# Per-block orders of issue on TensorE, ScalarE and VectorE in a six-layer Mamba kernel

## What was changed

The three loops over blocks now carry one list for each sort of block. No operation is added, dropped or resized; no buffer or bank changes. What moves, by `k % 4` (n = k + 1):

- PE: where block n is of kind 1 (`k % 4` of 1 and 2), `decays(k, 7)` goes ahead of `turn_x(k, 3)` and `project_out(k, 0)`. For 3 the three are `project_out`, `decays`, `turn_x`. For 0 as before (`turn_x`, `project_out`, `decays`).
- ACT: for 0, `inverse_root(k, 0)` and `square_second(k)` go ahead of `exps(k, 7)`. For 0 and 1, `square_x(n + 1, 0)` goes behind both `silu_z` and the table load after them. For 2 and 3 as before.
- DVE: `gate_y(k, 0)` ahead of `weigh(k, 3)` for 0 and 3; `h_of(n, 1)` ahead of `gate_y(k, 0)` for 1; `add_skip(k, 1)` ahead of `bias_dt(n)` for 0, 2 and 3; `add_skip(k, 2)` ahead of the third tap for 0 and 2; `norm_out(k, 1)` ahead of `rows_of_cum(n)` for 2 and 3. In block 0 alone, `weigh(0, 1)` ahead of `h_of(1, 0)`.

The lines that move, each as in the lists of its sort:

```diff
 # PE, k % 4 in (1, 2)
+decays(k, 7)
 turn_x(k, 3)
 project_out(k, 0)
-decays(k, 7)
 mix_states(k, 4)
 sum_dt(n)
 project_raw(n)
 # PE, k % 4 == 3
-turn_x(k, 3)
 project_out(k, 0)
 decays(k, 7)
+turn_x(k, 3)
 # ACT, k % 4 == 0
 softplus(n)
-exps(k, 7)
 inverse_root(k, 0)
 square_second(k)
+exps(k, 7)
 scale_x(n)
 # ACT, k % 4 in (0, 1)
 silu_bc(n)
-square_x(n + 1, 0)
 silu_z(n, 0)
 silu_z(n, 1)
 act.preload_act_table_set("natural_log_exp_and_others")
+square_x(n + 1, 0)
 # DVE, k % 4 in (0, 3)
+gate_y(k, 0)
 weigh(k, 3)
-gate_y(k, 0)
 h_of(n, 1)
 # DVE, k % 4 == 1
 weigh(k, 3)
+h_of(n, 1)
 gate_y(k, 0)
-h_of(n, 1)
 # DVE, k % 4 in (0, 2, 3)
 weigh(k, 4)
+add_skip(k, 1)
 bias_dt(n)
-add_skip(k, 1)
 gate_y(k, 1)
 finish_dt(n)
 # DVE, k % 4 in (0, 2)
 add_tap(n, 1)
+add_skip(k, 2)
 add_tap(n, 2)
-add_skip(k, 2)
 gate_y(k, 2)
 # DVE, k % 4 in (2, 3)
-rows_of_cum(n)
 norm_out(k, 1)
+rows_of_cum(n)
 x_dt(k, 3)
```

More of the change, by code:

```diff
@@ L618, in _ @@
             for k in range(LAST):
+                n = k + 1
                 if k:
@@ L1167, in _ @@
                 n = k + 1
[L1168 to L1178, removed]
+                if k % 4 == 0:
+                    if k:
+                        project_out(k - 1, 3)
+                    turn_x(k, 1)
+                    decays(k, 2)
+                    decays(k, 3)
+                    mix_states(k, 0)
+                    mix_states(k, 1)
+                    decays(k, 4)
+                    turn_x(k, 2)
                     mean(n, 1)
[L1180 to L1183, removed]
+                    decays(k, 5)
+                    mix_states(k, 2)
+                    mix_states(k, 3)
                     project_dt(n)
-                decays(k, 6)
-                if more:
+                    decays(k, 6)
                     turn_dt(n)
-                turn_x(k, 3)
-                project_out(k, 0)
-                decays(k, 7)
-                mix_states(k, 4)
-                if more:
+                    turn_x(k, 3)
+                    project_out(k, 0)
+                    decays(k, 7)
+                    mix_states(k, 4)
                     sum_dt(n)
                     project_raw(n)
-                mix_states(k, 5)
-                project_out(k, 1)
-                if more:
+                    mix_states(k, 5)
+                    project_out(k, 1)
                     project_x(n, 0)
@@ L1203, in _ @@
                     project_out(k, 2)
-                mix_states(k, 6)
-                if more:
+                    mix_states(k, 6)
                     gram(n)
[L1207 to L1210, removed]
+                    mix_states(k, 7)
+                    if n + 1 < NBLOCK:
+                        mean(n + 1, 0)
+                    turn_x(n, 0)
+                    decays(n, 0)
+                    decays(n, 1)
+                elif kind(n) == 1:
+                    if k:
+                        project_out(k - 1, 3)
+                    turn_x(k, 1)
+                    decays(k, 2)
+                    decays(k, 3)
+                    mix_states(k, 0)
+                    mix_states(k, 1)
+                    decays(k, 4)
+                    turn_x(k, 2)
+                    mean(n, 1)
+                    decays(k, 5)
+                    mix_states(k, 2)
+                    mix_states(k, 3)
+                    project_dt(n)
+                    decays(k, 6)
+                    turn_dt(n)
+                    decays(k, 7)
+                    turn_x(k, 3)
+                    project_out(k, 0)
+                    mix_states(k, 4)
+                    sum_dt(n)
+                    project_raw(n)
+                    mix_states(k, 5)
+                    project_out(k, 1)
+                    project_x(n, 0)
+                    turn_parts(n)
+                    project_bc(n)
+                    project_z(n, 0)
+                    project_z(n, 1)
+                    project_out(k, 2)
+                    mix_states(k, 6)
+                    gram(n)
+                    mix_states(k, 7)
+                    if n + 1 < NBLOCK:
+                        mean(n + 1, 0)
+                    turn_x(n, 0)
+                    decays(n, 0)
+                    decays(n, 1)
+                else:
+                    if k:
+                        project_out(k - 1, 3)
+                    turn_x(k, 1)
+                    decays(k, 2)
+                    decays(k, 3)
+                    mix_states(k, 0)
+                    mix_states(k, 1)
+                    decays(k, 4)
+                    turn_x(k, 2)
+                    mean(n, 1)
+                    decays(k, 5)
+                    mix_states(k, 2)
+                    mix_states(k, 3)
+                    project_dt(n)
+                    decays(k, 6)
+                    turn_dt(n)
+                    project_out(k, 0)
+                    decays(k, 7)
+                    turn_x(k, 3)
+                    mix_states(k, 4)
+                    sum_dt(n)
+                    project_raw(n)
+                    mix_states(k, 5)
+                    project_out(k, 1)
+                    project_x(n, 0)
+                    turn_parts(n)
+                    project_bc(n)
+                    project_z(n, 0)
+                    project_z(n, 1)
+                    project_out(k, 2)
+                    mix_states(k, 6)
+                    gram(n)
+                    mix_states(k, 7)
+                    if n + 1 < NBLOCK:
+                        mean(n + 1, 0)
@@ L1666, in _ @@
                 n = k + 1
[L1667 to L1672, removed]
+                if k % 4 == 0:
+                    if k:
+                        inverse_root(k - 1, 3)
+                    exps(k, 2)
+                    exps(k, 3)
                     square_x(n, 1)
-                exps(k, 4)
-                if more:
+                    exps(k, 4)
                     rstd_of(n, 1)
-                exps(k, 5)
-                if more:
+                    exps(k, 5)
                     copy_dt(n)
-                exps(k, 6)
-                if more:
+                    exps(k, 6)
                     softplus(n)
-                exps(k, 7)
-                inverse_root(k, 0)
-                square_second(k)
-                if more:
+                    inverse_root(k, 0)
+                    square_second(k)
+                    exps(k, 7)
                     scale_x(n)
-                inverse_root(k, 1)
-                if more:
+                    inverse_root(k, 1)
                     act.preload_act_table_set("silu_and_others")
@@ L1693, in _ @@
                     silu_bc(n)
-                if n + 1 < NBLOCK:
-                    square_x(n + 1, 0)
-                if more:
                     silu_z(n, 0)
@@ L1699, in _ @@
                     act.preload_act_table_set("natural_log_exp_and_others")
[L1700 to L1703, removed]
-                    copy_gram(n)
-                if n + 1 < NBLOCK:
-                    rstd_of(n + 1, 0)
-                if more:
+                    if n + 1 < NBLOCK:
+                        square_x(n + 1, 0)
+                    if k % 2 == 0 and k >= 2 and pass_of(k) + 1 < NPASS:
+                        exp_a(pass_of(k) + 1)
@@ new lines, in _ @@
+                    inverse_root(k, 2)
+                    copy_gram(n)
+                    if n + 1 < NBLOCK:
+                        rstd_of(n + 1, 0)
+                    exps(n, 0)
+                    exps(n, 1)
+                elif k % 4 == 1:
+                    if k:
+                        inverse_root(k - 1, 3)
+                    exps(k, 2)
+                    exps(k, 3)
+                    square_x(n, 1)
+                    exps(k, 4)
+                    rstd_of(n, 1)
+                    exps(k, 5)
+                    copy_dt(n)
+                    exps(k, 6)
+                    softplus(n)
+                    exps(k, 7)
+                    inverse_root(k, 0)
+                    square_second(k)
+                    scale_x(n)
+                    inverse_root(k, 1)
+                    act.preload_act_table_set("silu_and_others")
+                    silu_x(n, 0)
+                    silu_tapped(n)
+                    silu_bc(n)
+                    silu_z(n, 0)
+                    silu_z(n, 1)
+                    act.preload_act_table_set("natural_log_exp_and_others")
+                    if n + 1 < NBLOCK:
+                        square_x(n + 1, 0)
+                    if k % 2 == 0 and k >= 2 and pass_of(k) + 1 < NPASS:
+                        exp_a(pass_of(k) + 1)
+                    inverse_root(k, 2)
+                    copy_gram(n)
+                    if n + 1 < NBLOCK:
+                        rstd_of(n + 1, 0)
+                    exps(n, 0)
+                    exps(n, 1)
+                else:
+                    if k:
+                        inverse_root(k - 1, 3)
+                    exps(k, 2)
+                    exps(k, 3)
```

(189 more changed lines are left out.)

## What the kernel has to compute

```python
def mamba2(x, Win, conv_w, conv_b, dt_bias, A_log, D, gnorm, Wout):
    zxbcdt = x @ Win                      # z, xBC, dt
    xc = conv_b + sum(xp[:, k:k+l, :] * conv_w[k] for k in range(4))
    xBC = silu(xc)                        # xs, B, C
    dt = softplus(dt + dt_bias)
    dA = exp(dt * -exp(A_log))
    h = dA_t * h + xdt_t * B_t            # scan over time; y = h . C_t
    y = ys + D * xs
    y = y * silu(z)
    return rmsnorm(y, gnorm) @ Wout

for i in range(6):
    xt = xt + mamba2(rmsnorm(xt, t_norm[i]), ...)   # along time
    xb = xb + mamba2(rmsnorm(xb, b_norm[i]), ...)   # along bands
```

## Baseline

| what | value |
|---|---|
| time, median of 3 (lowest to highest) | 1090.24 us (1088.55 to 1093.8) |
| profiled execution: its time, its span | 1085.9 us, 1084.2 us |
| busy share of the span | PE 88%, DVE 79%, ACT 73%, POOL 32% |
| chain that ended last, by engine | PE 52%, issue 17%, ACT 13%, DVE 12%, POOL 4% |
| PE share of slices, blocks' stretch | 8 to 9 tenths; granted clock 9 tenths or more |
| L1954 DVE `weigh`, kind 0 and 1 | 300.4 us busy, 192 times |
| L1497 ACT `exps` | 248.8 us busy, 480 times, 598 ns each |
| L1961 DVE `add_skip` (two instructions a call) | 473 ns each |
| L1974 DVE `gate_y` | 692 ns each |

### Its profile

The page is one execution under the profiler, slowest core; times in us unless marked ns, Lnnn a source line. Parts: engine busy times, 40 slices in busy tenths (PEclk is TensorE's granted clock), DMA queues, the critical chain, the costliest instruction groups (busy, mean ns, idle before and its releaser), DMA issues.

```text
span 1084.2 us, 47206 instructions
## 1 busy us (share of the span) xinstructions
PE 949.7 (88%) x20094; PEld 555.5 (51%) x20094; DVE 854.1 (79%) x1382; ACT 796.0 (73%) x1560; POOL 349.7 (32%) x391
## 2 busy tenths in 40 slices
PE   4799898899888988989899989988898988799995
PEld 2455454545454544555555545554455545457863
DVE  5689787888877887879889878987698877786654
ACT  3788786887788777878878788887788876436722
POOL 8611131132131311311413223113113113476375
PEclk9899999999999999999999999999999999798978
DMA  3403101100111101011001011011011002155732
GB/s 76 151 18 101 33 17 32 40 23 16 23 35 34 38 3 33 17 36 43 17 15 32 26 34 39 4 34 34 17 42 37 15 15 81 41 149 146 191 77 43
DMA packets 111753, 50.34 MB, mean 46 GB/s; under 512 B 85752, under 2 KB 104504, under 8 KB 111544
## 3 DMA queue, kind: packets, MB, share of 16 engines
q1 hardware_dynamic: 98072, 41.54, 14.9%
q0 software_dynamic: 3072, 3.15, 1.2%
q10 hardware_dynamic: 10400, 2.62, 1.1%
HBM read 24.66 MB, written 10.49 MB: 32 GB/s over the span
## 4 chain that ended last, share of the span: by engine, by line
PE 52%; issue 17%; ACT 13%; DVE 12%; POOL 4%; DMA 1%; SPq 0%; ACTq 0%; DVEq 0%; POOLq 0%
PE ybank L1122 9%; PE ring L1027 8%; PE ring L1102 4%; PE ring L1061 4%; ACT em L1497 4%; PE ring L1047 3%; PE oss L1137 3%; DVE em L1954 3%; PE ring L979 2%; PE ring L1038 2%; PE oss L1140 2%; DVE yt L1961 2%; POOL xs L657 2%; POOL zs L657 2%; PE ring L1079 2%
## 5 line engine op out<-in xcount | busy, mean ns | idle before, releaser
L1954 DVE TENSOR_TENSOR em<-em,gs 128x1536 f32<-128x1536 f32 (+1 forms) x192 | 300.4, 1584 | 11.1 <-ACT em L1497 10.4
L1497 ACT ACTIVATE em<-ring 128x512 f32<-128x512 f32 x480 | 248.8, 598 | 24.6 <-PE ring L1102 20.0
L1122 PE MATMUL ybank<-em,xdt 64*32 64x64 f32 (+1 forms) x12288 | 180.3, 237 | 27.4 <-issue 26.0
L1122 PEld LDWEIGHTS ybank<-em,xdt 64*32 64x32 f32 x12288 | 150.5, 105 | 89.3 <-issue 61.4
L598 POOL TENSOR_TENSOR ysq<-yg 128x512 f32<-128x512 f32 x72 | 84.9, 1179 | 282.2 <-DVE yg L1974 282.2
L1102 PE MATMUL ring<-rt,lt 128*64 128x512 bf16 x960 | 146.0, 393 | 19.1 <-ACT em L1497 12.2
L1961 DVE SCALAR_TENSOR_TENSOR yt<-xs,col,ybank 128x256 f32<-128x256 f32 x192 | 83.1, 473 | 25.0 <-PE ybank L1122 25.0
L1982 DVE TENSOR_TENSOR on<-oss,rr 128x256 f32<-128x256 f32 x96 | 40.4, 421 | 78.8 <-ACT rr L1514 73.9
L605 POOL TENSOR_TENSOR x_t<-on,x_b 128x256 f32<-128x256 f32 x48 | 41.7, 869 | 180.3 <-DVE on L1982 180.3
L1102 PEld LDWEIGHTS ring<-rt,lt 128*64 128x64 bf16 x960 | 44.5, 109 | 103.6 <-issue 40.3
L605 POOL TENSOR_TENSOR x_b<-on,x_b 128x256 f32<-128x256 f32 x48 | 35.1, 730 | 193.8 <-DVE on L1982 193.8
(11 more groups left out here) (312 smaller groups left out, 1834.6 us busy)
## 6 DMA issues: line engine op xcount, KB each, us to landing
x_b<-x_t SPq DMA_DIRECT2D x48, 128.0 KB
rt<-wcat SPq DMA_DIRECT2D x64, 96.0 KB, 2.2
cm<-bc SPq DMA_DIRECT2D x24, 224.0 KB, 2.6
rt<-lt SPq DMA_DIRECT2D x120, 24.0 KB
sorted_y<-yt ACTq DMA_DIRECT2D x10, 256.0 KB, 2.9
sorted_x<-h_b SPq DMA_DIRECT2D x4, 512.0 KB, 4.4
cw<-in_L_conv_t_cw SPq DMA_DIRECT2D x6, 320.0 KB
cw<-in_L_conv_b_cw SPq DMA_DIRECT2D x6, 320.0 KB
```

The source lines that it names most:

```text
L1122: mm = pe.matmul(ybank[QUAD * q:QUAD * (q + 1), ab, to:to + hi - lo], xdt[m % 2][rows, 8 * (i % 2) + 4 * first + q, r, :], em[rows, p % EM ...
L1497: emptied(act.activation(em[:, p % EM_SLOTS, :, HALF * j:HALF * (j + 1)], o.rearrange("p (h t) -> p h t", h=HEADS), ACT.Exp), "seg", n, i, ...
L1954: dve.tensor_tensor(e, e, gs[n % 2][:, i:i + 1, 0:wide].to_broadcast([P, HEADS, wide]), ALU.mult).then_inc(s_w, 1)
```

## Measured

Slower: a run takes 0.95% more time than it did.

The changed kernel takes 1099.88 us (median of 7, 1093.76 to 1109.76) against 1090.24 us (median of 7, 1088.55 to 1095.55): ratio 1.0095, 95% interval [1.006, 1.013]. It is slower by about 10 us. Some executions run over 1.5% longer than the fastest of their kernel, at a lower granted clock: ratios leave them out and medians keep them, so the two can differ.

The account below looks back on a forecast made before the run. PE, running nearly without a gap in fixed order, was taken to hold the end for most of the blocks' stretch, so only waits change. Sum: 5 + 4 - 3, so 1096 us, range 1084 to 1104.

Parts of the forecast that it names:

- Sort 0, last exponentials: Six blocks: exponentials start about 2.3 us later, behind root and square; `project_raw` waits 0.8 us a block, 5 us in all.
- Sort 1, last decays: Six blocks: decays, now ahead of x's turn and output projection, wait for pair 6's banks; up to 1 us each, about 4 in all.
- Sorts 2 and 3: Eleven blocks: `add_skip` fills DVE's idle 0.86 us, dt sum comes sooner; 0.2 to 0.3 us a block, 3 us gained.
- Squares behind the SiLUs and the third tap behind the skip: Squares moved behind the SiLUs and the late third tap: work moved within slack, no change in time.

## Afterwards

### Why the forecast of 1096 us held, and which of its steps did not

The forecast was slower by 6 us; it came out slower by 9.6 us. Direction and range held, but the sum left out one of the largest costs and counted a gain that was eaten up. The profile has +6.4 us in sort 0 (a sort is `k % 4`), +4.9 in sort 1 and +0.4 in sorts 2 and 3 together, against 5, 4 and -3 in the forecast. That sort 0 came out near is in part luck, since its 6.4 us hold the forgotten cost as well.

**Main cause.** Three reorderings together make the kernel slower: the early gate on VectorE, the root ahead of the last exponentials on ScalarE, and the last decays ahead of the projection on TensorE. With all three put back the kernel took 1087.70 us, ratio 0.9989 [0.9958, 1.0021], against 1.0095 [1.006, 1.013] for the whole change. How the loss is shared among them is not settled. By the ratio the early gate comes first: with it alone put back 1.0017 [0.9983, 1.0051], with ScalarE's order alone put back 1.0041 [0.9999, 1.0083], with TensorE's alone 1.0095 [1.005, 1.0141]. The medians don't bear this order out: 1097.07, 1096.53 and 1098.31 us, each only 1.6 to 3.4 us under the changed kernel. Nor do the blocks, 864.9 us together in the changed kernel's profile: 858.8 with the gate put back, 858.1 with ScalarE's order, 864.7 with TensorE's. By these the first two weigh about alike; no time shows a share for the third, and the first two put back without it were not tried. The parts don't add up one by one either: the early gate alone, in the kernel before, gave 1.0012 [0.9971, 1.0053], as some blocks took up its delay in other stretches.

**Step that failed: the early gate had no term in the sum.** The forecast gave the gate's move ahead of the fourth weigh no price, and so took it as free. In sorts 0 and 3 the gate now runs a whole weigh earlier than the normalised x. The gate starts POOL's square; the weigh holds the square back, and the square then holds VectorE back when the normalised x comes, which took 1.53 us in place of 0.68 and which the projection of dt waits for. TensorE's stretch from the second mean to the dt projection grew by 0.76 us in sort 0 and 0.84 us in sort 3, some 8 us over ten blocks. Not all of that reached the end: in the profile with the gate put back, the blocks of these two sorts took 4.7 us less together. With the square cut to 32 columns and the order unchanged, the normalised x fell to 0.73 us and the stretch to +0.34 and +0.12.

**Sort 0, last exponentials: the right wait, its size in part by luck.** The forecast had `project_raw` wait about 0.8 us a block for its banks; the stretch from the dt sum to `project_raw` grew by 0.72 us, and by 0.00 with ScalarE's order put back. But the forecast's own times, a start at 213.81 and banks free at about 215, make that wait 1.2 us, and the way there was mis-sized too. In block 4 the exponentials came 1.47 us later after the turning of dt, not 2.3. Softplus came not 0.9 but 0.49 us later (it starts 1.96 us behind the start of dt's turning, against 1.47 before); root and square took 1.34 us and not 1.55; and before, the exponentials had waited 0.25 us for TensorE anyway. Behind it 0.36 us a block came back.

**Sort 1, last decays: right in the stretch, not confirmed in the time.** The forecast had the last decays wait for their banks, up to 1 us a block and 4 us in all; the stretch from the turning of dt to its sum grew by 0.82 us, 0.9 in five of six blocks. Yet with TensorE's order put back the ratio stayed 1.0095. Half of those blocks kept 0.57 us: there the normalised x stands ahead of the gate. So the gate now lies between it and the next weigh, and the square falls later and meets that weigh. In block 13 of the kernel with all three put back the weigh starts 0.98 us behind the dt projection and takes 2.22 us, where before it started 0.39 us behind it and took 1.92, and the bias waits for it (POOL's square, weigh, bias):

```profile
...
545.17 1.04 POOL L598 TENSOR_TENSOR ysq<-yg 128x512 f32<-128x512 f32 x1 [6.26 <-DVE yg L2105]
...
545.60 2.22 DVE L2085 TENSOR_TENSOR em<-em,gs 128x1536 f32<-128x1536 f32 x1
...
547.74 0.28 DVE L1995 TENSOR_TENSOR dtv<-ring,head 128x128 f32<-128x128 f32 x1
...
```

What TensorE's order costs in the end is left open.

**Sorts 2 and 3: the gain of 3 us was mis-sized.** The forecast took VectorE's idle 0.86 us ahead of the bias as filled by the skip, so that dt's sum comes sooner. In sort 2 it came 0.27 us later. There the changed kernel has the normalised x ahead of the gate as well, a move that its list of moves does not name, and block 6 shows what that does (POOL's square, weigh, the turning of dt, skip, bias):

```profile
...
285.98 1.04 POOL L598 TENSOR_TENSOR ysq<-yg 128x512 f32<-128x512 f32 x1 [6.74 <-DVE yg L2105]
286.41 1.69 DVE L2085 TENSOR_TENSOR em<-em,gs 128x1024 f32<-128x1024 f32 x1
...
287.46 0.66 PE L1001 MATMUL ring<-ident,dtf 128*128 128x128 f32 x4 [0.31 <-ACTq L1550]
...
288.02 0.86 DVE L2092 SCALAR_TENSOR_TENSOR yt<-xs,col,ybank 128x256 f32<-128x256 f32 x2
...
288.81 0.28 DVE L1995 TENSOR_TENSOR dtv<-ring,head 128x128 f32<-128x128 f32 x1
...
```

The same place in the kernel before (dt projection and weigh):

```profile
...
283.15 0.68 PE L989 MATMUL ring<-h_b,wdt 64*32 64x256 f32 x16
283.32 1.20 DVE L1954 TENSOR_TENSOR em<-em,gs 128x1024 f32<-128x1024 f32 x1
...
```

The weigh now starts 0.50 us behind the dt projection (285.91) and not 0.17, since the gate lies ahead of it, and it meets the square and takes 1.69 us and not 1.20. So VectorE's idle time is gone, the skip begins late and pushes the bias 1.35 us behind the start of dt's turning, where it was 0.69 behind (284.70 and 285.39). Something was gained further on, between `project_raw` and `project_x`: 0.13 us in sort 2 and 0.33 in sort 3, with all three parts put back as well, some 2.4 us over eleven blocks. In sort 3 the early gate took that away: its blocks came out 0.04 us shorter on average, and 0.57 us shorter with the gate put back.

**Steps that held.** Squares behind the SiLUs and the third tap behind the skip: the stretches from `project_x` over the B and C and z projections to the gram matrix changed by at most 0.02 us in the means of all four sorts.

### What to carry to other kernels

When a step is moved up, list what it starts on other engines, and ask which instruction of its own engine will then run beside that. Here the moved gate itself cost little; the square that it released on GpSimd cost more, because it was held until the weigh's end and then held up the normalised x, which the next projection waits for. Ahead of a step that frees PSUM banks, count who takes those banks next; and judge a reordering by its stretches between fixed marks, block by block, since the part of this kernel that was not touched moved by more than the whole effect from one execution to the next.

### What the hardware showed that was not expected

In these runs a GpSimd square that started while a weigh ran on VectorE ended only behind the weigh, even a short one: 32 columns took 1.69 us, against 0.24 us where they met no weigh, and 512 columns 2.49 us, against 1.04 us for one that started ahead of its weigh (block 6 of the changed kernel). It then goes ahead of VectorE's next instruction: the normalised x (two inputs in SBUF) ended 0.54 us behind the square and took 1.53 us. Where the normalised x started first, as in block 4 of the kernel before, it kept its 0.68 us and the square took 0.38 us more (1.42).
